# Two mixing items ahead of the last transposes, and the last stores of y issued by ScalarE

### What is the reference?

```python
# attention layer (linear attention), then layer norm
Q, K = relu(x @ wq.T) / SCALE, relu(x @ wk.T) / SCALE
V, U = x @ wv.T, silu(x @ wu.T)
O = srms_norm(Q @ (K.T @ V)) * U            # per head
y = layernorm(x + O @ wo.T)
# expert-mixed attention layer, then layer norm
logits = l2norm(y) @ l2norm(sim) - sigmoid(gates)
w = masked_softmax(logits)                  # tokens x 16 experts
mix = lambda proj: einsum('ne,neh->nh', w, einsum('nc,ech->neh', y, proj))
q, k, v = mix(q_proj), mix(k_proj), mix(v_proj)
ao = causal_softmax(q @ k.T * scale) @ v
z = layernorm(y + einsum('enh,ehc->nc', einsum('ne,nh->enh', w, ao), o_proj))
```

### Which lines change?

The body of the mixing loop on TensorE becomes a function, `mix_item`, otherwise as it was. Items 0 and 1 are multiplied ahead of the last chunk's `ltrans` and `wtrans`, one before each. The eight float32 stores of y of the last chunk move from SyncE's program to the end of ScalarE's program in this stage.

```diff
 # sp_wo
             for i in range(3):
                 load_y(e, i)
             store_w(7)
-            for p in range(8):
-                store_y(56 + p)
 # pe_wo
             stats(127)
+            mix_item(e, 0)
             ltrans(7)
+            mix_item(e, 1)
             wtrans(7)
 # ac_wo
+            for m in range(56, 64):
+                p = m % 8
+                e.wait_ge(s_ln, 2 * m + 2)
+                e.dma_start(
+                    fmap(y32_s)[:, 2 * p:2 * p + 2, 7 * 512:8 * 512],
+                    abuf[:, (2 * m) % 20:(2 * m) % 20 + 2, :]
+                ).then_inc(s_yst[m // 2 % 5], 16)
+        def mix_item(e, x):
+            i, pi, g, hf = items[x]
+            if x == 0:
+                e.wait_ge(s_pq, 64)
+                e.wait_ge(s_av, 128)
+            elif x == 2:
+                e.wait_ge(s_wte, WTE * 8)
...
+            e.wait_ge(s_yb[i % 3], 16 * (i // 3 + 1))
+            if x >= 3:
+                e.wait_ge(s_mixs, steps_before[x - 3] + 1)
+            for j in range(NCH):
+                for nn in range(2):
+                    mm = e.matmul(
+                        pPE[x % 3][:, nn * 512:(nn + 1) * 512],
...
+            mm.then_inc(s_pe, 1)
         def pe_mix(e):
-            for x, (i, pi, g, hf) in enumerate(items):
...
+            for x in range(2, len(items)):
+                mix_item(e, x)
```

More of the change, by code:

```diff
@@ L1183, in steps_of_tile @@
             return steps_before[x + 1]
-        def pe_mix(e):
-            for x, (i, pi, g, hf) in enumerate(items):
[L1187 to L1221, removed]
@@ new lines, in mix_item @@
+        def mix_item(e, x):
[5 more added lines that the diff above has]
+                e.wait_ge(s_wte, WTE * 8)
+            elif x == 16:
+                e.wait_ge(s_pqb, 64)
+            elif x == first_of[1]:
+                e.wait_ge(s_pk, 64)
+            elif x == first_of[2]:
+                e.wait_ge(s_pv, 64)
+            if x in trans_at:
+                k = trans_at[x]
+                src = qtm if k < 8 else ktm2
+                e.wait_ge(s_mixs,
+                          steps_of_tile(k // 8, 4 * (k % 8) + 3))
+                if k > 0:
+                    e.wait_ge(s_t3v, k)
+                for u in range(4):
+                    mm = e.transpose(pT3[:, u * 128:(u + 1) * 128],
+                                     src[:, 4 * (k % 8) + u, :],
+                                     identb[:])
+                mm.then_inc(s_t3, 1)
+            e.wait_ge(s_yb[i % 3], 16 * (i // 3 + 1))
[5 more added lines that the diff above has]
+                        pPE[x % 3][:, nn * 512:(nn + 1) * 512],
+                        ybf[i % 3][:, j,
+                                   (g % 2) * 128:(g % 2 + 1) * 128],
+                        wpart(pi, hf, j, nn),
+                        start=(j == 0), stop=(j == NCH - 1))
+            mm.then_inc(s_pe, 1)
```

### What does the profiler show before the change?

One profiled execution on the slowest core, in us unless ns is written; L12 is line 12 of the kernel. 1 busy time (PEld: TensorE's weight loads), 2 busy tenths in 40 slices (PEclk: granted clock), 3 DMA queues, 4 the chain that ended last, 5 costly groups with the idle time before them and its releaser, 6 DMA issues.

```text
span 4807.9 us, 55404 instructions; the slowest of 8 cores (4792.9 to 4807.9 us)
## 1 busy us (share of the span) xinstructions
PE 4629.4 (96%) x21270; PEld 1999.7 (42%) x21270; DVE 1795.3 (37%) x2185; ACT 719.0 (15%) x1167; POOL 144.7 (3%) x220
## 2 busy tenths in 40 slices
PE   6999999999999999999999789999999998999997
PEld 2444444443344444333333234444444443444443
DVE  0000000022222222235444535454454566466555
ACT  0000000022222222222222000000000000222331
POOL 1000000000000000000000000000000000000001
PEclk9999999999999999999999889999999999999998
DMA  9732500051116111445555752151115110232223
GB/s 160 133 78 71 105 35 36 36 114 53 53 53 123 51 35 51 108 123 166 150 157 147 159 113 62 36 105 44 36 36 105 44 36 26 72 102 93 90 82 116
DMA packets 252211, 408.17 MB, mean 85 GB/s; under 512 B 13963, under 2 KB 145804, under 8 KB 246244
## 3 DMA queue, kind: packets, MB, share of 16 engines
q1 hardware_dynamic: 188596, 262.01, 17.5%
q0 software_dynamic: 63360, 142.62, 16.2%
HBM read 378.77 MB, written 118.10 MB: 103 GB/s over the span
## 4 chain that ended last, share of the span: by engine, by line
PE 92%; DVE 3%; DMA 2%; issue 1%; another core or an unknown queue 1%; ACT 0%; DVEq 0%; SPq 0%; POOL 0%; ACTq 0%; POOLq 0%
PE pE L1215 27%; PE pQU L585 19%; PE pP L452 18%; PE pO L1491 9%; PE pW L895 8%; PE pR L863 2%; DMA ar0a<-wkT 1%; PE pB L565 1%; PE pN L554 1%; DMA ybf<-ybf_s 1%; PE pS L1402 1%; PE pS L1434 1%; PE pS L1405 1%; PE pL L1421 1%
## 5 line engine op out<-in xcount | busy, mean ns | idle before, releaser
L1215 PE MATMUL pE<-arena,ybf 128*128 128x512 bf16 x4096 | 888.7, 379 | 3.5 <-DVE accf L1246 3.5
L1215 PEld LDWEIGHTS pE<-arena,ybf 128*128 128x128 bf16 x4096 | 400.4, 98 | 484.5 <-issue 6.2
L1491 PE MATMUL pO<-waoT,arena 128*128 128x512 bf16 x2048 | 532.2, 380 | 0.0
L1238 DVE TENSOR_TENSOR wstage<-pE,wrt 128x1024 bf16<-128x1024 f32 x192 | 235.2, 1225 | 641.0 <-PE pE L1215 640.9
L895 PE MATMUL pW<-ou,arena 128*128 128x512 bf16 x2048 | 464.6, 380 | 2.4 <-DVE osb L665 2.4
L520 DVE CAST vtmr<-pP 128x1024 bf16<-128x1024 f32 x64 | 78.4, 1225 | 875.7 <-PE pP L452 875.7
L1246 DVE TENSOR_REDUCE accf<-wstage 128x128 f32<-128x1024 bf16 x176 | 335.1, 1904 | 18.9 <-DVE wstage L1238 0.9
L895 PEld LDWEIGHTS pW<-ou,arena 128*128 128x128 bf16 x2048 | 190.7, 98 | 311.9 <-issue 99.9
L1620 ACT ACTIVATE pt<-pS 128x512 bf16<-128x512 f32 (+2 forms) x144 | 80.6, 559 | 1491.5 <-PE pS L1408 1424.7
L1491 PEld LDWEIGHTS pO<-waoT,arena 128*128 128x128 bf16 x2048 | 198.9, 98 | 232.5 <-issue 5.0
L1215 PE MATMUL pE<-ar1b,ybf 128*128 128x512 bf16 x1024 | 234.2, 390 | 44.4 <-DMA ybf<-ybf_s 40.9
(11 more groups left out here) (193 smaller groups left out, 3872.2 us busy)
## 6 DMA issues: line engine op xcount, KB each, us to landing
ybf<-ybf_s SPq DMA_DIRECT2D x56, 1024.0 KB, 6.4
xb<-xbf_s SPq DMA_DIRECT2D x24, 2048.0 KB, 10.2
xs<-x_fm SPq DMA_DIRECT2D x128, 256.0 KB, 3.2
y_s<-abuf SPq DMA_DIRECT2D x64, 512.0 KB, 4.4
ys<-y_s SPq DMA_DIRECT2D x128, 256.0 KB, 2.8
z_fm<-a POOLq DMA_DIRECT2D x64, 512.0 KB, 3.2
xb<-x_fm POOLq DMA_DIRECT2D x32, 512.0 KB, 14.7
xbf_s<-xb SPq DMA_DIRECT2D x8, 2048.0 KB, 8.2
```

Source lines behind the costliest of these rows:

```text
L1215: mm = e.matmul(pPE[x % 3][:, nn * 512:(nn + 1) * 512], ybf[i % 3][:, j, (g % 2) * 128:(g % 2 + 1) * 128], wpart(pi, hf, j, nn), start=(j ...
L1238: e.tensor_tensor(wstage[:, :, :], pPE[x % 3][:].rearrange("p (a b) -> p a b", a=8), wrt[:, g, 8 * hf:8 * hf + 8] .rearrange("p (a o) -> p ...
L1491: mm = e.matmul(pO2[:, n % 2, :], arena0[:, ei, k * 128:(k + 1) * 128], waoT(c)[:, ei, :], start=(ei == 0), stop=(ei == E - 1))
```

### What were the times without the change?

| | |
|---|---|
| time, median of 3 | 4811.51 us (4810.19 to 4812.95) |
| profiled execution, its own time | 4809.39 us |
| its span, slowest core | 4807.9 us (cores 4792.9 to 4807.9) |
| granted TensorE clock, mean of a core | 0.984 to 0.986 |
| TensorE matmul busy | 4629.4 us, 96% |
| VectorE busy | 1795.3 us, 37% |
| ScalarE busy | 719.0 us, 15% |

### Faster or slower?

Change in run time: -0.31%.

The kernel takes 4797.47 us against 4812.31 us in the runs beside it (medians of all eight executions of each). One and three of these were slow executions, some 10% and more longer, so from here on times are of undisturbed executions alone: 4797.5 against 4811.5 us, 14.1 us less. The ratio taken over these is 0.9969, 95% interval 0.9956 to 0.9982.

The account below looks back on a forecast made before the run. TensorE was taken to bound the stretch, waiting for VectorE, then data. Item 16 starting 16 to 20 us sooner, plus some more from a faster last load, was taken as 23 us: 4788 us, between 4768 and 4802.

Parts of the forecast that it names:

- Filled waits at the transposes: TensorE between output projection and first mixing items: one 7.0 us item in each of two waits, item 6 about 8 us sooner.
- Big load later with the VectorE chain: Item 0 delays the first transposes and the whole VectorE chain by 4.1 us; the big weight load starts at about 2713.
- Loads for items 6 to 11 ahead of the big load: With stores on ScalarE, these loads leave at about 2669, 2689 and 2705 us and land ahead of the big load.
- 31 us for each load that meets the big load: Loads for items 12 to 17, at 31 us each, land near 2752, 2783 and 2814; item 16 starts near 2810 to 2814.
- forecast gain of 23 us: Whole stretch: 16 to 20 us at item 16, some more from a faster last load; nothing later takes it back.
- item 16 at 2830 us: Start of item 16 in the kernel before, from which the forecast counted 16 to 20 us gained.
- Other side, all waits come back behind the big load, for 4815.6 us: Strongest way to the other side: the big load paces the whole stretch, starts 4.1 us later, and all waits return.

### Why was the prediction right in direction, and its gain too large by half?

**Main cause.** Behind the first mixing items a 12 MB load of q and k weights by GpSimd (the big load) starves the loads of y, and on every core of both kernels TensorE gets past the last starved pair of items only when that load is over, 145 to 149 us after the last statistics (the sums for the first layer norm's last chunk). Before, four items were then still to do ahead of item 16, the first to use the other half of the q weights; after the change two. That one pair, 13.9 us, is nearly all of the gain: the stretch from the statistics to item 16 fell from 177.3 to 162.3 us (medians of the cores), and the time from 4811.5 to 4797.5 us. With the k weights' part of that load held back, the same changed kernel took 4756.3 us and its waits for y on the slowest core fell from 39.9 to 4.1 us.

**Filled waits at the transposes: nearly right in size, and worth nothing alone.** The forecast had an item in each of two waits of TensorE, and so item 6 start 8 us sooner. Counted from the statistics it did so by 9.5 us (60.0 to 50.5 on the slowest cores), but not all by the filled waits: before, item 6 started 0.2 us after its load had landed, at 59.8, so the moved stores gave a share. With the stores moved alone it started at 56.3 (median of the cores), and the items took it from there to 50.5, 5.8 us. With the two items ahead alone, and the stores on SyncE, the kernel took 4812.9 us and the stretch 4.1 us more than before: what TensorE had won it waited again, on the slowest core 14 us at item 6 for a load behind the stores and the rest for the big load.

**Big load later with the VectorE chain: right, but smaller.** The forecast had item 0 hold up the routing on VectorE and with it, through the last stores of y, the start of the big load, by 4.1 us; measured were 2.8 us (54.2 to 57.0 after the statistics, medians of the cores) and 4.4 on the slowest. In the medians 2.3 us of it are VectorE's chain (the last bfloat16 store of y left at 49.7 instead of 47.4); the rest is that store's longer landing.

**Loads for items 6 to 11 ahead of the big load: right, and the part that pays.** The forecast had the moved stores let these loads of y leave first. They landed 29, 45 and 61 us after the statistics on the slowest core, having left at 20, 36 and 50; the big load began at 58. With the stores moved alone the kernel took 4801.4 us, against 4811.0 us for the kernel before in the same runs. There the load for items 10 and 11 and the big load left within 0.8 us of each other, and two of eight cores, on which the big load was first, kept the old pattern, with stretches of 173 and 175 us beside 161 to 166 on the others. The time is that of the slowest core, so the items ahead earn their place by sending that load 6 us sooner, which settled the race on all eight cores (159.9 to 165.3 us). These are the cores of one profiled execution of each kernel; the 3.9 us between the two times are not clear of the noise.

**31 us for each load that meets the big load: the step that failed.** The forecast divided 93.5 us by three loads, had the loads for items 12 to 17 land 97, 128 and 159 us after the statistics and let the last of them set item 16. They landed at 107, 149 and 152, and the pair before, items 14 and 15, set the end at 149. The average mixed three rates: of the three loads in the trace before, the first was partly served ahead of the big load, the second took 44 us from the landing of the one before it (80.4 to 124.3) inside it, and the last came in as it ended. A load wholly inside cost 43 us in the trace after, and the three still queued at its end landed 0.9, 4.4 and 7.9 us behind it. With 43 us a load the forecast's sum gives about 152 us for item 14 and, a pair later, 166 for item 16; it was 165.4. The forecast gain of 23 us becomes 12 (178.2 less 166, where the slowest core before stood at 178.2); 12.8 us was measured between the slowest cores, 15.0 in the median of the cores. A smaller slip went the other way: the forecast had item 16 at 2830 us in the kernel before, where a row broke off; it started at 2833.3. That the time still came inside the stated range, 4768 to 4802 us, is owed to its width.

Why 43: while both have work, the two queues pass the same number of packets. In the kernel before they passed 1595 of the big load and 1563 of y in 22 us while mostly the q weights came in, and 809 and 810 in 20 us with the k weights. A packet of y is about 509 bytes; one of the big load was 1990 and then 3970 bytes. A load of y is 2048 pieces of 512 bytes, so by these rows it takes an estimated 29 us beside the first kind and 51 us beside the second. The load that took 43 us met both. The Trainium skill says that each DMA engine takes whole packets in turn from the queues that have work ("DMA: Bandwidth & Descriptors", Queues, rings and completion order); the packet counts here agree.

**Other side, all waits come back behind the big load, for 4815.6 us: only on the face of it.** On the slowest core 39.9 us of 40.9 came back, in the median of the cores 38.4 of 45.0. But one pair more was done by then.

### What carries over to other kernels?

Where a stretch waits for the end of a large transfer, count the work that is done when it ends: time won ahead of it is kept only if one more piece of work gets its data past it. A load that everything waits for should not stand in a queue behind stores that it does not need. And the time of a small load beside a large one is read from one that lies wholly inside, beside packets of the same size, not from an average over its edges. Holding the large one until it is needed was worth more here, 42 us of the stretch, than the reordering with its 15.

### What did the runs show of the hardware?

Two queues with work shared the DMA engines by packets, not by bytes: 1563 packets of y passed for 1595 of the q weights, and 810 for 809 of the k weights, though the latter were four and eight times as large. So a 1 MB load of y took 43 us where it took 9 to 11 shortly before, and 6.3 (median) once the q weights were in and the k weights held. No run changed the size of y's own packets.

Some way into a wait TensorE's granted clock was at one half, 1.2 of 2.4 GHz: it had been idle since 2745.6 us when this line of the table by stretches begins, in the kernel after on its slowest core (us, busy time of PE, PEld, DVE, ACT and POOL, PEclk, DMA share, GB/s):

```profile
2750.00:2760.00 10.00, 0.00 (x0) 0.00 (x0) 0.00 (x0) 0.00 (x0) 0.00 (x0) 0.50 1.03 178
```

The pair of items behind each wait then took 16.79 and 16.60 us instead of the 13.97 us of a pair at the full clock, so these waits for data cost 2.6 to 2.8 us on top of themselves. With the stores moved alone, pairs behind waits of 7.3 and 31.6 us took 15.40 and 15.49 us.
